# A graph-attention layer with routed experts on one NeuronCore: four of the sixteen units of expert weights split on GpSimd, and another order of a graph's step

## The chip, the cores and the metric

The kernel runs on one core of one Trainium2 chip. The metric is the device time of one execution in microseconds; of the kernel before, three timed runs are given with their median, and one further execution was taken by the hardware profiler.

## The reference, cut to what matters

Sixteen graphs of 512 nodes with 256 channels go through one attention layer over a shared adjacency mask, then through a layer with 8 experts, of which each node uses the best two.

```python
x = x + gnn(layernorm(x), W, a, beta, adj)
x = x + ffn(layernorm(x), Wg, bg, W1, b1, W2, b2)

def gnn(x, W, a, beta, mask):
    h = einsum('bnc,cf->bnf', x, W)
    s1, s2 = h @ a[:F], h @ a[F:]
    e = leaky_relu(s1[:, :, None] + s2[:, None, :], 0.2) * mask
    return elu(softmax(e, axis=2) @ h + beta * h)

def ffn(x, Wg, bg, W1, b1, W2, b2):
    logits = x @ Wg + bg
    vals, idx = top_k(logits, 2)
    weights = one_hot(idx) * softmax(vals)
    h = einsum('bsd,edf->bsef', x, W1) + b1
    a, g = split(h, 2)
    return sum_e(weights[e] * ((silu(a) * g)[e] @ W2[e] + b2[e]))
```

Expert weights: W1 is 8 x 256 x 1024, W2 is 8 x 512 x 256, in float32.

## The kernel before, in words

The work has two stages. In the **graph stage** `graph_steps` runs 20 steps; each step works on up to five graphs at different ages, `G[0]` (the newest: its projection h) to `G[4]` (the oldest: its gate, its choice of experts, its scattering). `G[1]` and `G[2]` are in attention, four tiles of 128 nodes each; `G[3]` gets its first residual, its second layernorm and its transposition. The step of every engine is a list written out by hand, one list in each engine's block, and an engine does its list in order; the engines meet at semaphores only. Steps 0 to 5 are unrolled, the steps up to 13 run in a loop of two, the rest are unrolled. In the **expert stage** 71 tiles of 256 rows each go through two matrix products.

TensorE (`pe`) transposes x (`transpose_x`), projects it (`project`, L769), transposes and multiplies attention tiles (`transpose_p`, `attend`, L801), and at the end of a step spreads s2 and transposes the normalised rows (`spread_s2`, `transpose_x1`). ScalarE (`sc`) empties PSUM (`evict_xT`, `evict_h` L997, `probs_t`), adds s1 (`plus_s1`, into `at_s`), takes exponentials (`probs`, `exp_z`), normalises (`normalise_x1`, into `xn2f`). VectorE (`ve`) does the leaky step (`leaky`, on `at_s`), mask and row maximum (`scores`, into `em`), `attended` (into `zb`), both residual sums (`residual`, `x1`), the statistics of both layernorms (`moments1` L1127, `moments2` L1337), `shift2` (into `nm`, L1323), `low_rows`, and the routing. GpSimd (`pool`) makes the mask at the start (L574), and in each step `rstd2` (ve, rs: L621, L624), `scaled_h` (beta times h into `zb`, L615), `rstd1` for the next graph (L561, L565), and eight `scatter` DMAs (L634), which write the rows of one graph to the experts' lists in memory. The step's list on GpSimd is in that order.

The expert products need the weights as two float16 parts, high and low, both scaled by 64. The weights come in 16 units, each 1024 columns of W1 and 512 of W2 on 128 partitions. SyncE loads a unit in float32 (`load_weights`, L434 and L435) into one of five staging places; four of them lie in the last units' own room in `w1h`/`w2h` and `w1l`/`w2l`, so a place is free again when the unit before in it is done (`SLOT`). `weights_high` on ScalarE writes the high part (L1029, L1030), `weights_low` on VectorE the low part (L1315, L1316):

```python
SPLIT = (0, 4, 7, 10, 13, 15, 16)
act_(w1h[:, u, :], w1, ACT.Copy, scale=SW).then_inc(whi_done, 1)
ve.scalar_tensor_tensor(w1l[:, u, :], w1, SW, w1h[:, u, :], ALU.mult, ALU.subtract)
```

`SPLIT` says which units a step treats: step 0 units 0 to 3, step 1 units 4 to 6, step 2 units 7 to 9, step 3 units 10 to 12, step 4 units 13 and 14, step 5 unit 15; `weight_units(G)[0:1]`, `[1:2]` and so on in the lists are their places within the step. GpSimd takes no part in it before.

Of the kernel before, what the change touches and what calls it, by code (L numbers as in the profile page):

```python
# [25 lines left out]
ALU = mybir.AluOpType  # L26
# [19 lines left out]
def build_gat_moe(nc, x, adj, gW, ga, gbeta, Wg, bg, W1, b1, W2, b2, out):  # L46
# [171 lines left out]
    with ExitStack() as ctx:  # L218
# [83 lines left out]
        wlo_done = sem("wlo_done")  # L302

# [108 lines left out]
        def _(sp):  # L412
# [127 lines left out]
        def _(pool):  # L540
# [76 lines left out]
            def rstd2(q, s):  # L617
# [6 lines left out]
                pool.tensor_tensor(rs2[:, :], ve2[:, :], halfs[:, :], ALU.pow).then_inc(rs2_done, 1)  # L624

# [38 lines left out]
        def _(pe):  # L664
            def step(G):
# [244 lines left out]
        def _(sc):  # L910
# [4 lines left out]
            def step(G):  # L915
                if G[1]:
                    plus_s1(G[1], 1)
                for u in weight_units(G)[0:1]:
                    weights_high(u)
                if m := tile_at(G, 0, 2):  # L920
                    probs_t(*m)
                if m := tile_at(G, 0, 1):
                    probs(*m)
                if G[1]:
                    plus_s1(G[1], 2)
                if G[0]:
                    evict_xT(*G[0])
                if m := tile_at(G, 1, 1):
                    probs(*m)
                for u in weight_units(G)[1:2]:  # L930
                    weights_high(u)
                if m := tile_at(G, 1, 2):
                    probs_t(*m)
                if G[1]:
                    plus_s1(G[1], 3)
                if G[4]:
                    gap_exp(*G[4])
                if m := tile_at(G, 2, 1):
                    probs(*m)
# [4 lines left out]
                if G[0]:
# [615 lines left out]
```

## Time and profile before

| what | us |
|---|---|
| median of three timed runs | 925.86 (925.75 to 926.89) |
| the profiled execution's own time | 924.24 |
| its span | 922.3 |
| TensorE busy | 845.0 (92%) |
| VectorE busy | 667.0 (72%) |
| ScalarE busy | 551.6 (60%) |
| GpSimd busy | 443.2 (48%) |

All rows come from the one profiled execution. Times in a timeline are microseconds from the start of the span. PE is TensorE, PEld its weight loads, DVE VectorE, ACT ScalarE, POOL GpSimd, SP SyncE; a q behind a name is that engine's sequencer or queue. An entry in brackets is the idle time just ahead of an instruction and what ended it.

### The profile page before, as it was taken

How to read it: one execution, taken by the hardware profiler on the slowest of the kernel's cores; microseconds unless marked ns; L12 is line 12 of the kernel's file. 1: busy time of each engine (PE TensorE's matmuls, PEld its weight loads, DVE VectorE, ACT ScalarE, POOL GpSimd, SP SyncE). 2: the span in 40 equal slices, each digit the busy share in tenths (PEclk: the TensorE clock that was granted, in tenths of full speed). 3: DMA queues.
4: the chain of work that ended last, by engine and by line, in shares of the span. 5: the costliest groups of instructions: out<-in, count | busy, mean ns of one | idle time of the engine just before them, and what ended most of it. 6: DMA issues, size and time to landing. Idle time of an engine off the chain costs nothing.

```text
span 922.3 us, 28423 instructions
## 1 busy us (share of the span) xinstructions
PE 845.0 (92%) x6799; PEld 746.1 (81%) x6800; DVE 667.0 (72%) x2376; ACT 551.6 (60%) x1179; POOL 443.2 (48%) x373
## 2 busy tenths in 40 slices
PE   4688799989999839999999999999999999999994
PEld 3467688878888738888888888888888888888884
DVE  5899899989988955776666666666666666666663
ACT  4789688788778644455555555555555555555552
POOL 4322577777777765444444444433333333444444
PEclk9899999999999968999999999999999999999998
DMA  8932544334433344645554444454555454454543
GB/s 295 344 115 103 196 154 164 138 124 168 160 126 123 142 111 140 134 69 70 69 69 62 66 63 67 68 69 64 68 68 70 69 69 69 69 69 63 68 63 37
DMA packets 137970, 98.07 MB, mean 106 GB/s; under 512 B 101136, under 2 KB 123984, under 8 KB 137808
## 3 DMA queue, kind: packets, MB, share of 16 engines
q1 hardware_dynamic: 110928, 61.75, 25.2%
q0 software_dynamic: 26592, 35.67, 23.2%
q8 instruction: 14, 0.23, 0.1%
q10 hardware_dynamic: 416, 0.26, 0.1%
q14 instruction: 20, 0.16, 0.1%
HBM read 32.33 MB, written 46.70 MB: 86 GB/s over the span
## 4 chain that ended last, share of the span: by engine, by line
PE 62%; POOL 14%; issue 9%; DVE 7%; ACT 3%; DMA 2%; SPq 2%; DVEq 1%; POOLq 0%; ACTq 0%
PE bank L726 38%; PE bank L872 18%; POOL expert_rows L634 11%; PE bank L801 2%; PE bank L769 2%; DVE st L1127 1%; POOL rs L624 1%; DMA w2h<-in_L_ffn_W_dram 1%; PE bank L826 1%; DMA out_dram<-ys,tok 1%; ACT xn2f L1019 1%; POOL rs L565 1%; DVE at_s L1355 1%; DVE em L1367 1%; SPq L434 1%
## 5 line engine op out<-in xcount | busy, mean ns | idle before, releaser
L649 POOL DMA_INDIRECT out_dram<-ys,tok x142 | 220.9, 1556 | 332.6 <-DVE ys L1515 286.0
L726 PE MATMUL bank<-xsT,w1h 128*128 128x256 f16 x2272 | 342.4, 273 | 1.3 <-DVE act L1483 1.3
L726 PEld LDWEIGHTS bank<-xsT,w1h 128*128 x2272 | 222.8, 98 | 28.0 <-issue 1.6
L1074 ACT ACTIVATE sil<-bank,b1T 128x256 f32<-128x256 f32 x284 | 133.9, 474 | 176.9 <-PE bank L726 147.1
L1483 DVE SCALAR_TENSOR_TENSOR act<-bank,b1S,sil 128x256 f32<-128x256 f32 x284 | 136.4, 483 | 130.0 <-ACT sil L1074 112.7
L726 PE MATMUL bank<-xsT,w1l 128*128 128x256 f16 x1136 | 217.5, 273 | 0.0
L634 POOL DMA_INDIRECT expert_rows<-xn,slot x128 | 147.2, 1150 | 55.3 <-issue 46.9
L872 PE MATMUL bank<-w2h,ah 128*128 x568 | 154.8, 273 | 2.4 <-DVE al L1505 2.4
L872 PE MATMUL bank<-w2l,ah 128*128 x568 | 154.8, 273 | 0.0
L872 PE MATMUL bank<-w2h,al 128*128 x568 | 154.8, 273 | 0.0
L1086 ACT ACTIVATE ah<-act 128x256 f16<-128x256 f32 x284 | 116.6, 411 | 54.5 <-DVE act L1483 53.5
L801 PE MATMUL bank<-hs,pT 128*128 128x257 f32 x512 | 124.0, 385 | 6.2 <-DVE zb L1379 5.2
L1505 DVE SCALAR_TENSOR_TENSOR al<-act,ah 128x256 f16<-128x256 f32 x284 | 118.7, 418 | 12.1 <-ACT ah L1086 9.2
L726 PEld LDWEIGHTS bank<-xsT,w1l 128*128 x1136 | 111.5, 98 | 13.2
L801 PEld LDWEIGHTS bank<-hs,pT 128*128 128x128 f32 x512 | 93.5, 191 | 20.3 <-issue 6.7
L769 PE MATMUL bank<-wxc,xT 128*128 128x258 f32 x256 | 69.1, 416 | 29.4 <-ACT hs L997 20.5
L1095 ACT ACTIVATE ys<-bank,wout 128x256 f32<-128x256 f32 x142 | 65.3, 466 | 39.5 <-PE bank L872 39.5
L769 PEld LDWEIGHTS bank<-wxc,xT 128*128 128x128 f32 x256 | 49.5, 206 | 41.8 <-ACT hs L997 13.1
L1515 DVE SCALAR_TENSOR_TENSOR ys<-b2b,wrow,ys 128x256 f32<-128x256 f32 x142 | 62.6, 481 | 7.6 <-ACT ys L1095 2.6
L872 PEld LDWEIGHTS bank<-w2h,ah 128*128 128x128 f16 x568 | 55.6, 98 | 9.1 <-issue 2.7
L872 PEld LDWEIGHTS bank<-w2h,al 128*128 128x128 f16 x568 | 55.6, 98 | 6.4
L872 PEld LDWEIGHTS bank<-w2l,ah 128*128 128x128 f16 x568 | 55.6, 98 | 6.4
(155 smaller groups left out, 1057.0 us busy)
## 6 DMA issues: line engine op xcount, KB each, us to landing
xt<-in_x_dram SPq DMA_DIRECT2D x16, 512.0 KB, 4.3
xr<-in_x_dram SPq DMA_DIRECT2D x16, 512.0 KB, 3.3
out_dram<-xr SPq DMA_DIRECT2D x16, 512.0 KB
w1h<-in_L_ffn_W_dram SPq DMA_DIRECT2D x7, 512.0 KB, 8.1
w1l<-in_L_ffn_W_dram SPq DMA_DIRECT2D x7, 512.0 KB, 6.8
expert_rows<-pad SPq DMA_DIRECT2D x9, 260.0 KB
out_dram<-ys,tok POOLq DMA_INDIRECT x142, 3.8
expert_rows<-xn,slot POOLq DMA_INDIRECT x128, 2.7
```

What stands on the lines that cost most here:

```text
L634: pool.indirect_dma_start(out=rows_d, out_offset=bass.IndirectOffsetOnAxis(ap=slot[s][:, i:i + 1], axis=0), in_=xn2[s][:, i % NI, :], in_o ...
L649: pool.indirect_dma_start(out=acc_d, out_offset=bass.IndirectOffsetOnAxis(ap=tok[s][:, j:j + 1], axis=0), in_=ys[s][:, j, :], in_offset=No ...
L726: i_ = pe.matmul(o, w[:, e * KC + k, f:f + P], xsT[s][:, h * KC + k, :], start=(n_ == 0), stop=(n_ == 3 * KC - 1))
L769: i_ = pe.matmul(bank[3 + n % 2][:, 0:C + 2], xT[:, k, n * P:(n + 1) * P], wxc[:, k, :], start=(k == 0), stop=(k == KC - 1))
L801: i_ = pe.matmul(bank[7][:, 0:C + 1], pT[i % 2][:, j, :], hs[s][:, j, 2:C + 3], start=(j == 0), stop=(j == NI - 1))
L872: i_ = pe.matmul(bank[y_bank(s, j)][:, 0:C], a[s][:, k, j * P:(j + 1) * P], w[:, e * KF + k, :], start=(n_ == 0), stop=(n_ == 3 * KF - 1))
L1074: act_(sil[m % 2][:, :], bank[2 + m][:, 0:T], ACT.Silu, bias=b1T[:, bass.ds(e * MT + m, 1)], scale=1.0 / (SX * SW)).then_inc(sil_done, 1)
L1086: act_(ah[s][:, m, :], act[m % 2][:, :], ACT.Copy, scale=SA / (SX * SW)).then_inc(ah_done, 1)
L1095: act_(ys[s][:, j, :], bank[y_bank(s, j)][:, 0:C], ACT.Identity, scale=wout[s][:, j:j + 1]).then_inc(yb_done, 1)
L1483: ve.scalar_tensor_tensor(act[m % 2][:, :], bank[2 + m][:, T:2 * T], b1S[:, bass.ds(e * MT + FA + m, 1)], sil[m % 2][:, :], ALU.add, ALU.m ...
L1505: ve.scalar_tensor_tensor(al[s][:, m, :], act[m % 2][:, :], SA / (SX * SW), ah[s][:, m, :], ALU.mult, ALU.subtract).then_inc(al_done, 1)
L1515: ve.scalar_tensor_tensor(ys[s][:, j, :], b2b[:, bass.ds(e, 1), :][:, 0, :], wrow[s][:, j:j + 1], ys[s][:, j, :], ALU.mult, ALU.add).then_ ...
```

## The change

Units 3, 6, 9 and 12 (`GP_UNITS`) are no longer treated by ScalarE and VectorE. GpSimd scales both parts of the staged unit in place, copies them to float16, and subtracts the copy: six instructions a unit, with a semaphore `wsc_done` between them and `wlp_done` at the end. `low_until` replaces the waits on `wlo_done` by waits on both engines' counts. Beside this the lists of a step are reordered on ScalarE, VectorE and, for `bias_rows` and `first_hidden`, on TensorE.

```diff
+        GP_UNITS = (3, 6, 9, 12)
+
+        def low_until(eng, n):
+            m = len([u for u in GP_UNITS if u < n])
+            wait(eng, wlo_done, 2 * (n - m))
+            wait(eng, wlp_done, 2 * m)
...
             def load_weights(u):
                 v = max([v for v in range(u) if SLOT[v] == SLOT[u]], default=-1)
-                wait(sp, wlo_done, 2 * (v + 1))
+                low_until(sp, v + 1)
...
             def step(G):
+                for u in weight_units(G)[0:1]:
+                    weights_low(u)
                 if G[3]:
                     rstd2(*G[3])
+                for u in weight_units(G)[1:2]:
+                    weights_low(u)
                 if G[1]:
                     scaled_h(*G[1])
+                for u in weight_units(G)[2:3]:
+                    weights_low(u)
                 if next_graph(G) and G[1]:
                     rstd1(*next_graph(G))
...
+            def weights_low(u):
+                if u not in GP_UNITS:
+                    return
+                w1, w2 = staged(u)
+                if u >= NCH - 4:
+                    low_until(pool, u)
+                pool.wait_ge(w_in[SLOT[u]], 32 * loads_until(u))
+                if u >= NCH - 4:
+                    low_until(pool, u - 1 if u > NCH - 3 else u - 3)
+                pool.nop(nofuse=True)
+                m = GP_UNITS.index(u)
+                pool.tensor_scalar(w1, w1, SW, 1.0, ALU.mult, ALU.mult).then_inc(wsc_done, 1)
+                pool.tensor_scalar(w2, w2, SW, 1.0, ALU.mult, ALU.mult).then_inc(wsc_done, 1)
+                pool.wait_ge(wsc_done, 4 * m + 1)
+                pool.tensor_copy(w1h[:, u, :], w1).then_inc(wsc_done, 1)
+                pool.wait_ge(wsc_done, 4 * m + 2)
+                pool.tensor_copy(w2h[:, u * KC:(u + 1) * KC, :], w2).then_inc(wsc_done, 1)
+                pool.wait_ge(wsc_done, 4 * m + 3)
+                pool.tensor_tensor(w1l[:, u, :], w1, w1h[:, u, :], ALU.subtract).then_inc(wlp_done, 1)
+                pool.wait_ge(wsc_done, 4 * m + 4)
+                pool.tensor_tensor(w2l[:, u * KC:(u + 1) * KC, :], w2, w2h[:, u * KC:(u + 1) * KC, :], ALU.subtract).then_inc(wlp_done, 1)
...
             def weights_high(u):
+                if u in GP_UNITS:
+                    return
...
             def weights_low(u):
+                if u in GP_UNITS:
+                    return
                 w1, w2 = staged(u)
-                ve.wait_ge(whi_done, 2 * u + 2)
+                if u >= NCH - 2:
+                    low_until(ve, u)
+                ve.wait_ge(whi_done, 2 * (u + 1 - len([v for v in GP_UNITS if v < u])))
```

The lists, one line of each engine's as an example: on ScalarE `probs` and `probs_t` now open the step ahead of `plus_s1(G[1], 1)`; on VectorE `negate` and `leaky(G[1], 2)` stand ahead of the first unit, and `moments1` ahead of `negate(G[1], 2)`; on TensorE `bias_rows` stands ahead of `attend` in one late step.

How the instructions stand is shown at three places. In their names `xt`, `hs`, `zb`, `xn` with a number are the buffers of alternate graphs, and the names in square brackets are the semaphores an instruction waits for.

On GpSimd, around the `rstd1` of graph 2, before:

```order
L581 IOTA pad 128x2 [waits padc]
L615 TENSOR_SCALAR zb_106<-hs_104,betat 128x1024 [waits gnn_in,h_sb]
L561 TENSOR_SCALAR ve_121<-mv_118 128x4 [waits ln1_mv]
L565 TENSOR_TENSOR rs_123<-ve_121,halfs 128x4 [waits h_sb,ve1_done]
L615 TENSOR_SCALAR zb_107<-hs_105,betat 128x1024 [waits h_sb]
```

and in the change:

```order
L633 TENSOR_SCALAR zb_106<-hs_104,betat 128x1024 [waits h_sb]
L656 TENSOR_SCALAR w1l<-w1l 128x1024 [waits w_in2]
L657 TENSOR_SCALAR w2l<-w2l 128x512
L659 CAST w1h<-w1l 128x1024 [waits wsc_done]
L661 CAST w2h<-w2l 128x512 [waits wsc_done]
L663 TENSOR_TENSOR w1l<-w1l,w1h 128x1024 [waits wsc_done]
L665 TENSOR_TENSOR w2l<-w2l,w2h 128x512 [waits wsc_done]
L571 TENSOR_SCALAR ve_121<-mv_118 128x4 [waits ln1_mv]
L575 TENSOR_TENSOR rs_123<-ve_121,halfs 128x4 [waits h_sb,ve1_done]
```

Unit 6 (`w1l`, `w2l`, waiting for `w_in2`) stands between the first `scaled_h` and the `rstd1` of graph 2; unit 3 stands in the same way ahead of that `scaled_h`, and units 9 and 12 behind the next two.

On ScalarE in step 1, around units 4 and 5, before:

```order
L1039 ACTIVATE at_s_109<-bank,hs_104 128x512 [waits h_sb,s2_ps]
L1039 ACTIVATE at_s_110<-bank,hs_104 128x512 [waits h_sb,s2_ps]
L1029 ACTIVATE w1h<-w1h 128x1024 [waits w_in0]
L1030 ACTIVATE w2h<-w2h 128x512
L1039 ACTIVATE at_s_109<-bank,hs_104 128x512 [waits em_done,h_sb,s2_ps]
L979 ACTIVATE xT<-bank 128x512 [waits h_ps,t1_done] x2
L1046 ACTIVATE pb_113<-em_111,nmax 128x512 [waits nm_done]
L1029 ACTIVATE w1h<-w1h 128x1024 [waits w_in1]
L1030 ACTIVATE w2h<-w2h 128x512
L1039 ACTIVATE at_s_110<-bank,hs_104 128x512 [waits em_done,h_sb,s2_ps]
L1046 ACTIVATE pb_114<-em_112,nmax 128x512 [waits nm_done]
```

and in the change:

```order
L1082 ACTIVATE at_s_109<-bank,hs_104 128x512 [waits h_sb,s2_ps]
L1082 ACTIVATE at_s_110<-bank,hs_104 128x512 [waits h_sb,s2_ps]
L1082 ACTIVATE at_s_109<-bank,hs_104 128x512 [waits em_done,h_sb,s2_ps]
L1089 ACTIVATE pb_113<-em_111,nmax 128x512 [waits nm_done]
L1072 ACTIVATE w1h<-w1h 128x1024 [waits w_in0]
L1073 ACTIVATE w2h<-w2h 128x512
L1020 ACTIVATE xT<-bank 128x512 [waits h_ps,t1_done] x2
L1072 ACTIVATE w1h<-w1h 128x1024 [waits w_in1]
L1073 ACTIVATE w2h<-w2h 128x512
L1089 ACTIVATE pb_114<-em_112,nmax 128x512 [waits nm_done]
```

The third `plus_s1` (`at_s`, waiting for `em_done`) and the first `probs` (`pb`) moved ahead of unit 4 (`w1h`, the first of these), and the two evictions of h (`hs_105`) follow directly where unit 6's copies were.

On VectorE at the same place, from the first `leaky` of graph 0 on, before:

```order
L1355 SCALAR_TENSOR_TENSOR at_s_109<-at_s_109 128x512 [waits a_done]
L1367 ISA em_111,rmax<-at_s_109,mask 128x512 [waits lr_done,masked]
L1367 ISA rmax 128x1
L1386 TENSOR_SCALAR nmax<-rmax 128x1 [waits em_done]
L1355 SCALAR_TENSOR_TENSOR at_s_110<-at_s_110 128x512 [waits a_done]
L1367 ISA em_112,rmax<-at_s_110,mask 128x512 [waits lr_done,masked]
L1367 ISA rmax 128x1
L1315 SCALAR_TENSOR_TENSOR w1l<-w1h 128x1024 [waits whi_done]
L1316 SCALAR_TENSOR_TENSOR w2l<-w2h 128x512
L1386 TENSOR_SCALAR nmax<-rmax 128x1 [waits em_done]
L1355 SCALAR_TENSOR_TENSOR at_s_109<-at_s_109 128x512 [waits a_done]
L1367 ISA em_111,rmax<-at_s_109,mask 128x512 [waits p_done,lr_done,masked]
```

and in the change:

```order
L1402 SCALAR_TENSOR_TENSOR at_s_109<-at_s_109 128x512 [waits a_done]
L1414 ISA em_111,rmax<-at_s_109,mask 128x512 [waits lr_done,masked]
L1414 ISA rmax 128x1
L1433 TENSOR_SCALAR nmax<-rmax 128x1 [waits em_done]
L1402 SCALAR_TENSOR_TENSOR at_s_110<-at_s_110 128x512 [waits a_done]
L1414 ISA em_112,rmax<-at_s_110,mask 128x512 [waits lr_done,masked]
L1414 ISA rmax 128x1
L1433 TENSOR_SCALAR nmax<-rmax 128x1 [waits em_done]
L1402 SCALAR_TENSOR_TENSOR at_s_109<-at_s_109 128x512 [waits a_done]
L1362 SCALAR_TENSOR_TENSOR w1l<-w1h 128x1024 [waits whi_done]
L1363 SCALAR_TENSOR_TENSOR w2l<-w2h 128x512
```

The third `leaky` moved ahead of unit 4, and the third `scores` (`em_111` again) now comes behind that unit; further on, the moments of graph 2 come directly behind unit 5.

## Rows read from the trace of the kernel before

**Rows 1.** The page's chain of waits: by engine, and by line
```profile
PE 62%; POOL 14%; issue 9%; DVE 7%; ACT 3%; DMA 2%; SPq 2%; DVEq 1%; POOLq 0%; ACTq 0%
PE bank L726 38%; PE bank L872 18%; POOL expert_rows L634 11%; PE bank L801 2%; PE bank L769 2%; DVE st L1127 1%; POOL rs L624 1%; DMA w2h<-in_L_ffn_W_dram 1%; PE bank L826 1%; DMA out_dram<-ys,tok 1%; ACT xn2f L1019 1%; POOL rs L565 1%; DVE at_s L1355 1%; DVE em L1367 1%; SPq L434 1%
```

**Rows 2.** Timeline of GpSimd, one steady step: start, length, line, operation, idle before
```profile
219.70 0.45 POOL L621 TENSOR_SCALAR ve<-mv 128x4 f32<-128x4 f32 x1
220.24 1.04 POOL L624 TENSOR_TENSOR rs<-ve,halfs 128x4 f32<-128x4 f32 x1
...
225.88 1.89 POOL L634 DMA_INDIRECT expert_rows<-xn,slot  x1 [0.52 <-issue]
...
237.56 0.45 POOL L621 TENSOR_SCALAR ve<-mv 128x4 f32<-128x4 f32 x1
```

**Rows 3.** Timeline of VectorE at the same place
```profile
221.31 0.16 DVE L1323 SCALAR_TENSOR_TENSOR nm<-mv,rs 128x4 f32<-128x4 f32 x1 [1.21 <-POOL rs L624]
...
221.54 1.41 DVE L1127 BATCH_NORM_STATS2 st<-xt 128x6 f32<-128x256 f32 x4
```

**Rows 4.** Stretches: length; busy PE, PEld, DVE, ACT, POOL; PEclk, DMA share, GB/s
```profile
20.04:36.05 16.01, 7.29 (x35) 5.82 (x35) 13.54 (x30) 10.72 (x17) 4.64 (x5) 0.79 0.88 312
36.05:51.39 15.34, 13.96 (x74) 11.37 (x72) 14.05 (x39) 13.91 (x26) 3.48 (x3) 1.00 0.77 270
51.39:70.74 19.35, 15.69 (x85) 12.39 (x82) 19.00 (x52) 15.63 (x29) 4.66 (x5) 1.00 0.28 102
70.74:92.64 21.90, 18.16 (x105) 15.74 (x105) 21.59 (x69) 19.71 (x36) 5.74 (x5) 0.92 0.29 108
```

**Rows 5.** Timeline of GpSimd at the first scatter
```profile
102.03 1.24 POOL L634 DMA_INDIRECT expert_rows<-xn,slot  x1 [5.48 <-issue]
```

**Rows 6.** Timeline of VectorE: one unit of weights and what follows it
```profile
74.11 1.21 DVE L1315 SCALAR_TENSOR_TENSOR w1l<-w1h 128x1024 f16<-128x1024 f32 x1
75.25 0.68 DVE L1316 SCALAR_TENSOR_TENSOR w2l<-w2h 128x512 f16<-128x512 f32 x1
75.85 1.21 DVE L1309 SCALAR_TENSOR_TENSOR xr<-zb,xr 128x1024 f32<-128x1024 f32 x1
```

**Rows 7.** Timelines of ScalarE and of VectorE at unit 4
```profile
28.85 1.06 ACT L1029 ACTIVATE w1h<-w1h 128x1024 f16<-128x1024 f32 x1 [4.54 <-DMA w2h<-in_L_ffn_W_dram]
...
30.53 1.23 DVE L1315 SCALAR_TENSOR_TENSOR w1l<-w1h 128x1024 f16<-128x1024 f32 x1 [1.37 <-ACT w2h L1030]
```

**Rows 8.** Lines L615 and L574 of GpSimd: lengths in ns, least, median, most
```profile
L615 POOL TENSOR_SCALAR zb<-hs,betat x16: 1123/1127/1672, 25.3 to 308.9; 128x1024 f32<-128x1024 f32 x16
...
L574 POOL TENSOR_SCALAR mask<-xr x4: 1104/1426/2076, 13.6 to 17.5; 128x512 f32<-128x512 f32 x4
```

**Rows 9.** Timelines of GpSimd and of VectorE where both use large tiles
```profile
40.92 1.12 POOL L615 TENSOR_SCALAR zb<-hs,betat 128x1024 f32<-128x1024 f32 x1
...
67.26 1.13 POOL L615 TENSOR_SCALAR zb<-hs,betat 128x1024 f32<-128x1024 f32 x1
...
26.13 1.35 DVE L1367 CUSTOM_DVE_ANT_0 em<-at_s,mask 128x512 f32<-128x512 f32 x1 [0.17 <-DVE at_s L1355]
...
63.59 0.69 DVE L1367 CUSTOM_DVE_ANT_0 em<-at_s,mask 128x512 f32<-128x512 f32 x1 [0.17 <-DVE at_s L1355]
...
67.47 1.45 DVE L1367 CUSTOM_DVE_ANT_0 em<-at_s,mask 128x512 f32<-128x512 f32 x1
...
89.98 2.07 DVE L1315 SCALAR_TENSOR_TENSOR w1l<-wst,w1h 128x1024 f16<-128x1024 f32 x1
...
309.03 1.53 DVE L1355 SCALAR_TENSOR_TENSOR at_s<-at_s 128x512 f32<-128x512 f32 x1
```

**Rows 10.** Timelines of SyncE (load 7) and ScalarE (unit 7, first eviction of graph 2)
```profile
28.27 0.46 SPq L434 DMA_DIRECT2D w1l<-in_L_ffn_W_dram  x1
...
42.56 1.05 ACT L1029 ACTIVATE w1h<-w1l 128x1024 f16<-128x1024 f32 x1
...
51.85 0.51 ACT L997 ACTIVATE hs<-bank,rs 128x258 f32<-128x258 f32 x1
```

More of the change, by code:

```diff
@@ L596, in step @@
                     scatter(*G[4], 2)
+                for u in weight_units(G)[3:4]:
+                    weights_low(u)
                 if G[4]:
@@ L677, in step @@
                     gate(G[4], 3)
+                if routed(G, BA):
+                    bias_rows()
+                if G[0]:
+                    transpose_x(G[0])
                 if routed(G, HA):
                     first_hidden(range(FA // 2))
-                if G[0]:
-                    transpose_x(G[0])
                 if m := tile_at(G, 1, 3):
@@ L915, in step @@
             def step(G):
+                if m := tile_at(G, 0, 1):
+                    probs(*m)
+                if m := tile_at(G, 0, 2):
+                    probs_t(*m)
                 if G[1]:
                     plus_s1(G[1], 1)
+                if G[1]:
+                    plus_s1(G[1], 2)
+                if m := tile_at(G, 1, 1):
+                    probs(*m)
                 for u in weight_units(G)[0:1]:
                     weights_high(u)
[L920 removed]
+                if G[0]:
+                    evict_xT(*G[0])
+                for u in weight_units(G)[1:2]:
+                    weights_high(u)
+                if G[4]:
+                    gap_exp(*G[4])
+                if m := tile_at(G, 1, 2):
                     probs_t(*m)
[L922 removed]
+                if m := tile_at(G, 2, 1):
                     probs(*m)
                 if G[1]:
[L925 to L934, printed above, removed]
                     plus_s1(G[1], 3)
[L936 to L939, printed above, removed]
                 if G[3]:
                     normalise_x1(*G[3])
+                if G[0]:
+                    evict_h(*G[0], 0)
+                if G[0]:
+                    evict_h(*G[0], 1)
+                if m := tile_at(G, 2, 2):
+                    probs_t(*m)
                 for u in weight_units(G)[2:3]:
                     weights_high(u)
[L944 to L949 removed]
                 if G[3]:
                     rows_high(*G[3])
+                if G[0]:
+                    evict_h(*G[0], 2)
                 if G[2]:
@@ L1199, in step @@
                     weights_low(u)
-                if G[4] and late(G):
-                    slots(G[4])
+                if next_graph(G):
+                    moments1(*next_graph(G))
                 if G[1]:
                     negate(G[1], 2)
-                if next_graph(G):
-                    moments1(*next_graph(G))
                 if G[1]:
@@ L1209, in step @@
                     moments1_end(*next_graph(G))
+                if G[4] and late(G):
+                    slots(G[4])
+                for u in weight_units(G)[2:3]:
+                    weights_low(u)
                 if G[4] and not late(G):
@@ L1213, in step @@
                     attended(*m)
+                if G[4] and not late(G):
+                    slots(G[4])
                 if routed(G, BA):
                     full_tiles(1)
-                if G[4] and not late(G):
-                    slots(G[4])
                 if routed(G, BA):
@@ L1223, in step @@
                     scores(G[1], 3)
-                for u in weight_units(G)[2:3]:
-                    weights_low(u)
                 if G[2]:
```

31 lines of the change are left out of this document (12 added, 19 removed).

## The prediction

> **What bounds the kernel now.** I read the views in this order: the page's chain of waits, the stretch table, the timelines of GpSimd (POOL) and VectorE (DVE), then single lines. The chain shows TensorE's expert stage, over 56% of it on two matmul lines, and behind it GpSimd's scatters [rows 1]. The change leaves the expert stage alone, so only the graph stage can move the time, by making it end earlier or later.
>
> The graph stage has two regimes. In the steady one each step's eight scatters follow one another on GpSimd without a break, and one round is a closed loop: GpSimd ends graph b's scatters and computes rs2 (219.70 to 221.28), DVE can then issue nm and the moments of the next graph (221.31 to 222.95), GpSimd needs those for the next rs1, and only then scatters again (225.88); the next round begins at 237.56, so the loop takes 17.86 us [rows 2, 3]. The early regime, up to the first scatter at 102.03, is DVE's: from 51.39 to 70.74 it is busy 19.00 of 19.35 us and to 92.64 21.59 of 21.90, while TensorE has 15.69 and 18.16 there [rows 4]. I cut it at the moments of graphs 2, 3, 4 and 5, at 36.05, 51.39, 70.74 and 92.64. The first scatter follows after the rs1 that those last moments feed, and 5.48 us of idle [rows 5], which I leave as it is. So what the change moves at 92.64 is carried by the loop to the end, one for one.
>
> **The change, part by part.**
>
> *Work taken off DVE and ScalarE.* A unit costs DVE 1.74 us, from the start of its first subtraction at 74.11 to the instruction behind the second at 75.85 [rows 6]. ScalarE loses about 1.6 us a unit as well, but it is not what ends these stretches (13.91 of 15.34, 15.63 of 19.35, 19.71 of 21.90) [rows 4]; I price that at nothing. Unit 3 leaves step 0. There DVE waits for a transfer anyway: ScalarE takes unit 4 at 28.85 when its weights land, after 4.54 us idle, and DVE follows at 30.53 [rows 7]. Earlier work does not bring those weights earlier. What helps is the order: leaky 2 and the first tile's exp now stand ahead of that wait. After unit 4 (30.53 to 32.27) DVE has one more em (0.68), then unit 5, whose copy ScalarE ends at about 33.0 after xT; unit 5 ends near 34.9 instead of 36.05: a gain of 1.15 us in stretch 1. Unit 6 falls in stretch 2, unit 9 in stretch 3, unit 12 in stretch 4, 1.74 each. In stretch 2 TensorE itself is busy 13.96 of 15.34 us, so of unit 6's 1.74 only about 0.7 could be had. With no cost at all on the other side the change would give 1.15 + 0.7 + 1.74 + 1.74 = 5.3 us.
>
> *Work put on GpSimd.* Each unit is six instructions there instead of four on two engines: scale, copy and subtract, each over 1024 and over 512 columns. Scaling 1024 columns has a row: 1.13 us [rows 8]; 512 I take as 0.6, and copies as the same. No row shows GpSimd subtract two large tiles. From below the bound is the scaling, 1.13 and 0.6; from above the slowest rate that a large operation shows here undisturbed, the mask's 1.10 us for 512 strided columns, so 2.2 and 1.1 [rows 8]. I take the upper end, since a subtraction reads two tiles and the mask's strided read is the row with more reading to do. A unit is then 1.13 + 0.6 + 1.13 + 0.6 + 2.2 + 1.1 = 6.8 us (5.2 at the lower end).
>
> A price only for comparison: the Trainium skill, "GPSIMD Engine Reference", section "Performance versus the Vector engine", measures tensor_tensor at 1.96 times VectorE's time and says to keep elementwise work on VectorE. By that the subtractions would take 2.4 and 1.3 us (an estimate from that page), and the sum below would be +4.9 instead of +3.5.
>
> *What that does to DVE.* This is the term that decides. GpSimd and DVE stop each other: while GpSimd scales zb at 67.26, DVE's em takes 1.45 us instead of 0.69; the same operation at 26.13 takes 1.35, a subtraction of weights at 89.98 takes 2.07 instead of 1.22, and leaky at 309.03 takes 1.53 instead of about 0.68 [rows 9]. All four read two tiles of SBUF. The moments at 221.54, beside a scaling of zb too, keep their 1.41 us [rows 3]. Of the five scalings of zb not beside moments that I looked at, four cost DVE 0.66, 0.76, 0.85 and 0.85 us and one (40.92) nothing: 0.62 on average of 1.13, so some 0.5 us is covered by DVE instructions that do not collide. A stretch also has moments that cover one operation whole; I take 0.6 covered. A unit then stops DVE for 2 x 0.53 (scale and copy, 1024) + 0 (the 512 ones) + 1.6 + 0.5 = 3.2 us. It gives back 1.74.
>
> *The sum.* Stretch 1: unit 3 runs from 25.3 to about 33; DVE idles from about 27.3 to 30.5, so only the subtractions count, 1.6: -1.15 + 1.6 = +0.45. Stretch 2: GpSimd runs unit 6 from about 34.6 and unit 9 from about 45, so 1.85 units fall here. DVE's 14.05 - 1.74 + 1.85 x 3.2 = 18.2 against 15.34: +2.9. Stretch 3: -1.74 + 0.5 (end of unit 9) = -1.25. Stretch 4: unit 12 waits for DVE's unit 11 and runs about 71 to 79: -1.74 + 3.2 = +1.45. Together **+3.5 us**.
>
> *What else moves.* rs1 of graph 2 comes behind unit 6, at about 43 to 44; evict_h took it at 51.85, so it is covered by some 4 us even if GpSimd lags. Load 7 now waits for unit 3's GpSimd work: issued at about 33.5 instead of 28.27, landing near 41; ScalarE takes it at 42.56 in the old order, and later in the new one [rows 10]. SyncE's loads 8 and 9 and x of graph 3 are queued behind it; each has slack. In the steady loop DVE does the same instructions between rs2 and the next moments, and the scatters wait for the same things, so I price the order there at nothing; its cover is that loop, and ScalarE's swaps stay 0.3 us or more ahead of TensorE. bias_rows earlier in the last steps: nothing.
>
> **The rivals.** (1) *Stops are small* and DVE's relief wins. If the subtraction costs 1.13 and 0.6, a unit stops DVE for 1.6 us: -0.65, 0, -1.5, -0.1 = -2.3; with no stops -5.3. For it: four operations of six are short, and one scaling of five cost nothing. Against: four of five did, and DVE is busy 98% from 51.39. The point is 1.74 us a unit. Time: 920.6 to 923.6, middle 922.5. (2) *GpSimd falls behind*: DVE's back-to-back operations hold it off, unit 3 ends past 35, load 7 lands past 43, and ScalarE stands at unit 7 with xT of graph 2 queued behind it; each us late is a us of TensorE. With 3 us late 932.4. Against: 1.5 us or more of slack. (3) *Nothing measurable*: relief and stops cancel within 0.2%, about 1.85 us, what a measurement can tell apart here: 925.9. (4) *It acts elsewhere*: the new order lengthens or shortens the steady loop; 0.2 us in 11 rounds is 2 us either way. DVE reaches nm 1.2 us before rs2 [rows 3], which speaks against it.
>
> **How the numbers follow.** The sum is against the profiled execution, 924.24 us (span 922.3); +3.5 gives 927.7. The median of the three timed runs is 925.86, 1.6 above, so I put the same 3.5 on it: 929.4. Chances: forecast 0.45, rival 1 0.24, rival 2 0.11, rival 3 0.15, rival 4 0.05 shared by both signs. Ends of the price: no stops gives 920.6; every operation stopping DVE in full (6.8 a unit) gives +2.2 + 9.6 - 0.7 + 5.1 = +16, 942. The range 921.5 to 936.0 leaves out the two tails; the forecast's own is 927.8 to 933. Faster by over 0.2%: 0.25; within: 0.18; slower: 0.57.
>
> **What would show it.** In the new profile: em, leaky and the residual in 35 to 80 us at 1.3 to 2.5 us instead of 0.7 and 1.2, right beside GpSimd's scale, copy and subtract; subtraction near 2.2; the four moments near 36.5, 54.7, 72.8 and 96.2; steady round still 17.86; expert stage unchanged. The forecast is wrong if those DVE instructions keep their lengths, if the subtraction is near 1.1 us, or if the round changes. Rival 2 is right if ScalarE idles on a DMA ahead of unit 7.

## The result and the profile after

| what | before | after |
|---|---|---|
| median of 9 runs each | 925.75 us (923.59 to 927.65) | 927.76 us (926.84 to 929.14) |
| ratio | | 1.0025, 95% interval 1.0014 to 1.0036 |
| the profiled execution: time, span | 924.24, 922.3 | 927.76, 926.0 |
| DVE moments of graphs 2, 3, 4, 5 start | 36.05, 51.39, 70.74, 92.64 | 38.45, 58.73, 76.83, 99.56 |
| first scatter starts | 102.03 | 104.11 |
| first expert matmul starts | 348.54 | 351.63 |

The changed kernel is slower by 2.0 us in the medians and by 3.5 between the two profiled executions. The sign and the place were forecast. The last three rows of the table show that the total hides something: the graph stage is 6.9 us late at the moments of graph 5 and only 2.1 us late at the first scatter.

The page of the changed kernel: busy time of the engines, and the chain of waits by engine.

```profile
PE 844.7 (91%) x6799; PEld 746.3 (81%) x6800; DVE 674.2 (73%) x2368; ACT 546.4 (59%) x1171; POOL 480.2 (52%) x397
...
PE 60%; POOL 13%; DVE 11%; issue 9%; DMA 2%; SPq 2%; ACT 2%; DVEq 1%; POOLq 0%; ACTq 0%
```

DVE gave away 8 subtractions, about 7 us, and is yet busy 674.2 us instead of 667.0; its share of the chain went from 7% to 11% [rows 1]. The stretch table of the changed kernel, cut at the same four moments (columns as in [rows 4]):

```profile
20.01:38.45 18.44, 8.31 (x33) 6.99 (x34) 15.48 (x27) 9.40 (x17) 16.18 (x13) 0.63 0.81 278
38.45:58.73 20.28, 15.69 (x75) 12.96 (x74) 19.72 (x35) 12.60 (x22) 18.51 (x14) 0.92 0.59 205
58.73:76.83 18.10, 14.17 (x74) 11.21 (x73) 17.40 (x48) 13.90 (x24) 5.12 (x5) 1.00 0.29 102
76.83:99.56 22.73, 17.02 (x102) 14.23 (x102) 22.55 (x67) 17.46 (x32) 15.25 (x11) 1.00 0.29 105
```

Against [rows 4] the stretches changed by +2.4, +4.9, -1.25 and +0.8 us. The third has no unit on GpSimd and shows the relief alone. In the second DVE has 19.72 us of work where it had 14.05, with four instructions fewer. Timeline of GpSimd, unit 9 of the second stretch:

```profile
48.00 1.47 POOL L656 TENSOR_SCALAR w1h<-w1h 128x1024 f32<-128x1024 f32 x1
49.44 1.04 POOL L657 TENSOR_SCALAR w2h<-w2h 128x512 f32<-128x512 f32 x1
50.44 2.01 POOL L659 CAST w1h<-w1h 128x1024 f16<-128x1024 f32 x1
52.40 1.07 POOL L661 CAST w2h<-w2h 128x512 f16<-128x512 f32 x1
53.44 2.12 POOL L663 TENSOR_TENSOR w1l<-w1h 128x1024 f16<-128x1024 f32 x1
55.52 1.60 POOL L665 TENSOR_TENSOR w2l<-w2h 128x512 f16<-128x512 f32 x1
```

and VectorE beside its last four instructions:

```profile
49.93 1.63 DVE L1362 SCALAR_TENSOR_TENSOR w1l<-w1l,w1h 128x1024 f16<-128x1024 f32 x1
51.48 1.52 DVE L1363 SCALAR_TENSOR_TENSOR w2l<-w2l,w2h 128x512 f16<-128x512 f32 x1
52.92 0.15 DVE L1423 RECIPROCAL rinv<-bank 128x1 f32<-128x1 f32 x1
53.11 0.48 DVE L1426 SCALAR_TENSOR_TENSOR zb<-bank,rinv,zb 128x256 f32<-128x256 f32 x1
53.51 2.60 DVE L1414 CUSTOM_DVE_ANT_0 em<-at_s,mask 128x512 f32<-128x512 f32 x1
56.04 0.08 DVE L1414 DVE_READ_ACCUMULATOR2_ANT rmax<- 128x1 f32 x1
56.04 2.17 DVE L1362 SCALAR_TENSOR_TENSOR w1l<-w1h 128x1024 f16<-128x1024 f32 x1
```

Read by the ends of the instructions: the em that began at 53.51, just behind GpSimd's subtraction (53.44), ends at 56.11, 0.55 us after the subtraction's end at 55.56, where alone it takes 0.69 in all. The subtraction of 512 columns ends 1.0 us after em, and DVE's next instruction 1.1 us after that (2.17 long instead of 1.22). So each waits for the other's end in turn. `attended` (zb at 53.11), with one operand in PSUM and one in SBUF, keeps its 0.48 us. The Trainium skill, "SBUF — State Buffer", section "Summary: rules for kernel authors", has it so: a VectorE operation with two SBUF inputs and a GpSimd operation that reads SBUF exclude each other, and the second to issue blocks fully. The trace agrees: 0.55 and 1.1 us behind the other engine's end here, and 0.48 us unchanged for `attended`.

### The profile page after: what moved, and what is told of

Its sections match the earlier page's. It is cut to its first block, busy times and chain, and to the rows that moved or that the text cites. A ratio compares the mean times of both kernels' runs of the same rounds, so it can differ in the third digit from the quotient of the medians.

```text
span 926.0 us, 28442 instructions
## 1 busy us (share of the span) xinstructions
PE 844.7 (91%) x6799; PEld 746.3 (81%) x6800; DVE 674.2 (73%) x2368; ACT 546.4 (59%) x1171; POOL 480.2 (52%) x397
## 4 chain that ended last, share of the span: by engine, by line
PE 60%; POOL 13%; DVE 11%; issue 9%; DMA 2%; SPq 2%; ACT 2%; DVEq 1%; POOLq 0%; ACTq 0%
PE bank L767 38%; PE bank L913 18%; POOL expert_rows L675 10%; DVE st L1170 2%; PE bank L842 1%; POOL rs L642 1%; DMA w2h<-in_L_ffn_W_dram 1%; DVE w1l L1362 1%; DVE em L1414 1%; DMA out_dram<-ys,tok 1%; POOL rs L575 1%; PE bank L867 1%; DVE w2l L1363 1%; PE bank L810 1%; DVE at_s L1402 1%
## 5 line engine op out<-in xcount | busy, mean ns | idle before, releaser
L810 PE MATMUL bank<-wxc,xT 128*128 128x258 f32 x256 | 65.3, 399 | 28.1 <-ACT hs L1038 15.3
```

The source lines that it names most:

```text
L810: i_ = pe.matmul(bank[3 + n % 2][:, 0:C + 2], xT[:, k, n * P:(n + 1) * P], wxc[:, k, :], start=(k == 0), stop=(k == KC - 1))
```

## The experiments

All times are medians, with a ratio to the kernel before as it was measured beside them. Its own median was 925.65 for e1 to e4, 925.50 for e6 to e9 and 926.37 for e10 to e12, so kernels of different groups are compared by their ratios. "Moments" are DVE's `moments1` of graphs 2, 3, 4, 5.

| kernel | moments | idle, start of first scatter | time | ratio (95%) |
|---|---|---|---|---|
| e1_order_only | 34.94 51.51 73.19 96.75 | 3.50, 104.21 | 929.81 | 1.0038 (1.0025 to 1.0051) |
| e2_gp_only | 40.79 60.81 81.06 103.95 | 0.77, 108.42 | 931.07 | 1.0047 (1.0034 to 1.0061) |
| e3_b2_late | 36.06 51.40 70.74 92.90 | 3.65, 100.46 | 925.09 | 0.9992 (0.9983 to 1.0002) |
| e4_write_only | 35.60 50.87 68.98 88.92 | 0.78, 93.47 | 916.72 | 0.9906 (0.9893 to 0.9920) |
| e6_b2_step14 | 35.66 51.00 70.35 91.94 | 3.64, 99.49 | 924.43 | 0.9996 (0.9983 to 1.0009) |
| e7_order_places | 34.57 50.03 69.44 91.44 | 3.50, 98.92 | 925.06 | 0.9992 (0.9983 to 1.0002) |
| e8_fill32 | 35.73 51.06 70.41 92.56 | 0.76, 97.03 | 920.86 | 0.9955 (0.9937 to 0.9974) |
| e8_fill64 | 36.00 51.34 70.69 92.29 | 0.78, 96.78 | 920.43 | 0.9950 (0.9928 to 0.9972) |
| e9_order_places_fill32 | 35.47 50.94 70.33 92.34 | 0.76, 96.87 | 920.35 | 0.9946 (0.9928 to 0.9964) |
| e10_unit12 | 35.64 50.97 70.31 93.21 | 0.79, 97.71 | 922.52 | 0.9964 (0.9949 to 0.9978) |
| e11_no_subtract | 36.86 52.13 70.24 90.72 | 0.76, 95.26 | 919.53 | 0.9932 (0.9917 to 0.9948) |
| e12_best | 34.51 49.97 69.37 91.53 | 0.77, 96.06 | 920.47 | 0.9936 (0.9923 to 0.9950) |

### The two halves of the change apart

e1_order_only is the changed kernel without units on GpSimd:

```diff
-        GP_UNITS = (3, 6, 9, 12)
+        GP_UNITS = ()
```

> The changed kernel with no unit on GpSimd: only the new order of the lists. Theory (GpSimd's weight work stops VectorE): without it the moments of graphs 2 to 5 start near 34.9, 50.5, 70, 92 us, that is about 1 us ahead of the kernel before instead of 2.4 to 7 us behind. Where the first scatter then stands is told by the second theory: if the 5.48 us of idle ahead of it is an instruction fetch held up by the transfers issued just before, it stays near 5 us and the time is 924.5 to 926, ratio 0.999 to 1.000. Rival (the new order itself costs the 2 to 3 us): the moments stay late and the ratio stays at 1.002 to 1.003.

e2_gp_only keeps `GP_UNITS = (3, 6, 9, 12)` and puts the lists of TensorE, ScalarE and VectorE back in the order of before; on VectorE, for example:

```diff
-                if G[1]:
-                    leaky(G[1], 2)
                 for u in weight_units(G)[0:1]:
                     weights_low(u)
+                if G[1]:
+                    leaky(G[1], 2)
```

> The kernel before with the four units on GpSimd and the old order of the lists. Theory (stops): moments of graph 5 at 99 to 101 us as in the changed kernel or a little later, since the old order does less ahead of unit 4; ratio to before 1.002 to 1.005, provided the idle ahead of the first scatter is short, about 0.8 us, as in the changed kernel. Rival (the order makes the loss): moments of graph 5 near 93 and ratio at or under 1.000.

In the medians each half alone is slower than both together (1.0038 and 1.0047 against 1.0025), though the intervals touch: the changed kernel's ends at 1.0036, e1's begins at 1.0025 and e2's at 1.0034. With the old order the four units cost 11.3 us at the moments of graph 5 (103.95 against 92.64); the new order takes 4.4 of them back. Without units on GpSimd the same order costs 4.1 (96.75), where the theory of e1 had 92. The reason stands in e1's timeline of VectorE, at unit 6:

```profile
38.55 1.23 DVE L1362 SCALAR_TENSOR_TENSOR w1l<-w1l,w1h 128x1024 f16<-128x1024 f32 x1 [1.26 <-ACT w2h L1073]
```

The same wait stands ahead of units 9 and 12 (0.92 and 0.89 us). The third unit of a step is now asked for early on VectorE, before ScalarE has copied it; the third units of steps 1, 2 and 3 are exactly 6, 9 and 12, so the changed kernel never pays this.

At graph 5, though, e1 is 2.8 us ahead of the changed kernel (96.75 against 99.56). It loses that lead behind it: its first scatter has 3.50 us of idle where the changed kernel has 0.77, and from there to the first scatter of the third round e1 takes 37.9 us (104.21, 122.68, 142.10), the changed kernel 35.7 (104.11, 121.90, 139.84). One scatter of e1's first round lasts 2.74 us instead of 0.96; what lengthened it is not shown.

e7_order_places puts the third unit back at its old places in the new order, with no unit on GpSimd:

```diff
+                for u in weight_units(G)[2:3]:
+                    weights_high(u)
                 if G[0]:
                     evict_h(*G[0], 0)
...
-                for u in weight_units(G)[2:3]:
-                    weights_high(u)
...
-                for u in weight_units(G)[2:3]:
-                    weights_low(u)
...
+                for u in weight_units(G)[2:3]:
+                    weights_low(u)
```

> The new order with no unit on GpSimd, and with each step's third unit at its old places on ScalarE (ahead of the first eviction of h) and on VectorE (behind the fourth scores). It tells whether the order-only variant was slow (929.8 us) because VectorE waited for ScalarE's third unit in each step (1.26, 0.92 and 0.89 us seen), or because of the rest of the order. If the former: the moments of graph 5 start at 92 to 94.5 instead of 96.75 and the time is 924 to 927. If the rest of the order costs it, for example the transposition of x queued behind a weight unit and the second eviction ahead of probs_t: moments at 96 to 97 and 929 to 930.

The moments of graph 5 go from 96.75 to 91.44, 1.2 us ahead of the kernel before (1.5 from stretch 1, 0.3 of it lost later). What e1 lost at graph 5 was thus the third unit's place, and the rest of the order is no loss at DVE. Whether it is a gain is less sure, since one profiled execution can stand 1 us from another there (see e9 and e12 below). The time stays at 0.9992, with an interval that takes in 1.

### Is it the reading?

e4_write_only replaces each unit's six instructions on GpSimd by eight memsets of the same tiles. It leaves out the values of both parts of units 3, 6, 9 and 12, which are zero. `w1p` is the unit's low part.

```diff
-                pool.tensor_scalar(w1, w1, SW, 1.0, ALU.mult, ALU.mult).then_inc(wsc_done, 1)
+                pool.memset(w1, 0.0).then_inc(wsc_done, 1)
...
-                pool.tensor_tensor(w1l[:, u, :], w1, w1h[:, u, :], ALU.subtract).then_inc(wlp_done, 1)
+                pool.memset(w1, 0.0)
+                pool.memset(w1p, 0.0).then_inc(wlp_done, 1)
```

> The changed kernel, where GpSimd's six instructions a unit are replaced by memsets of the same tiles (eight, the two subtractions as two each), so that units 3, 6, 9 and 12 are zeros instead of weights: the work on GpSimd is about as long, but reads nothing. Theory (VectorE is stopped by GpSimd work that reads SBUF while VectorE reads two tiles): VectorE's em, leaky and subtractions are back at 0.68 and 1.2 us, and the moments of graph 5 start at 91 to 92 us, 7 to 8 us earlier than in the changed kernel. If writes stop it as well: em and leaky stay at 1.3 to 2.6 us beside the memsets and the moments stay near 97 to 99. The whole time depends on the first scatter's idle: 0.8 us gives 921 to 923, 5.5 us gives 925 to 926.

Timeline of VectorE in this kernel, an em while GpSimd is in memsets from 25.26 to 30.7, and the one at 32.40, while GpSimd scales zb (30.74, 2.65 us long):

```profile
26.09 0.69 DVE L1418 CUSTOM_DVE_ANT_0 em<-at_s,mask 128x512 f32<-128x512 f32 x1 [0.17 <-DVE at_s L1406]
...
32.40 1.53 DVE L1418 CUSTOM_DVE_ANT_0 em<-at_s,mask 128x512 f32<-128x512 f32 x1
```

Writing does not stop DVE, reading does. The moments of graph 5 stand at 88.92, 10.6 us ahead of the changed kernel; 91 to 92 was expected. This is also the relief (less work on DVE, and the order) by itself: -0.5, -0.1, -1.2 and -2.0 us by stretch against before, 3.7 together.

e11_no_subtract keeps scaling and copying and replaces only the subtractions. It leaves out the low parts of the four units, which are zero.

```diff
-                pool.tensor_tensor(w1l[:, u, :], w1, w1h[:, u, :], ALU.subtract).then_inc(wlp_done, 1)
+                pool.memset(w1l[:, u, :], 0.0).then_inc(wlp_done, 1)
...
-                pool.tensor_tensor(w2l[:, u * KC:(u + 1) * KC, :], w2, w2h[:, u * KC:(u + 1) * KC, :], ALU.subtract).then_inc(wlp_done, 1)
+                pool.memset(w2l[:, u * KC:(u + 1) * KC, :], 0.0).then_inc(wlp_done, 1)
```

> The changed kernel with the two subtractions of each of the four units on GpSimd replaced by memsets of the low parts, so the low parts of these four units are zero and left out of the sums; scaling and the fp16 copies stay on GpSimd. With all of a unit's work replaced by writes (e4_write_only) the moments of graph 5 stood at 88.92, in the changed kernel at 99.56. Theory (DVE is stopped for as long as GpSimd's reading instructions last, and the subtractions, with two inputs each, are the longest: about 2.1 + 1.1 to 1.6 of a unit's 7 us): a half or more of the 10.6 us goes, moments of graph 5 at 92 to 95, time 919 to 922. Rival (a stop is a price per reading instruction or comes from scaling and copying as well as from the subtraction in the same measure): moments at 96 to 97.5, time 923 to 925.

More went than either theory said: the moments of graph 5 come to 90.72, and 8.8 of the 10.6 us are gone. The stretch table of e11, cut at its own moments:

```profile
20.07:36.86 16.79, 6.79 (x32) 5.62 (x33) 13.97 (x26) 9.66 (x16) 14.53 (x14) 0.70 0.87 308
36.86:52.13 15.27, 13.21 (x69) 10.79 (x68) 14.30 (x35) 11.29 (x19) 11.82 (x13) 1.00 0.70 255
52.13:70.24 18.11, 15.52 (x83) 12.38 (x81) 17.41 (x48) 15.22 (x27) 5.13 (x5) 1.00 0.33 112
70.24:90.72 20.48, 16.90 (x102) 14.24 (x102) 20.30 (x67) 17.46 (x32) 10.96 (x11) 1.00 0.32 116
```

and that of e4:

```profile
20.06:35.60 15.54, 5.55 (x22) 4.46 (x23) 11.94 (x27) 8.50 (x15) 13.28 (x17) 0.71 0.86 304
35.60:50.87 15.27, 14.73 (x75) 12.29 (x75) 12.47 (x35) 12.19 (x21) 11.04 (x17) 0.96 0.75 279
50.87:68.98 18.11, 15.86 (x85) 12.68 (x83) 17.41 (x48) 15.23 (x27) 4.72 (x5) 1.00 0.34 117
68.98:88.92 19.94, 17.41 (x106) 14.71 (x106) 19.76 (x66) 18.37 (x34) 11.32 (x13) 1.00 0.33 120
```

DVE's busy time over the four stretches is 61.6 us in e4, 66.0 in e11 and 75.2 in the changed kernel. So the stops are 13.6 us, 3.4 a unit: 1.1 from scaling and copying, 2.3 from the subtractions. They are uneven: by stretch 3.5, 7.2, 0 and 2.8 us. In the second stretch DVE works 1.8 us more in e11 than in e4 and the stretch is 15.27 us in both: there the stops from scaling and copying are free, and the subtractions pay for all the rest. That is why they account for more of the time (83%) than of the stops (68%).

### What became of the first scatter's idle time

In the kernel before, VectorE writes the last thing that the first scatter needs, and the scatter starts 5.9 us later. Timeline of VectorE of the kernel before:

```profile
95.99 0.16 DVE L1460 SCALAR_TENSOR_TENSOR slot<-ixf,rkr 128x8 int32<-128x8 f32 x1
```

The scatter stands at 102.03 with 5.48 us of idle and no releaser [rows 5]. In the changed kernel that idle is 0.77 us (timeline of GpSimd):

```profile
102.33 1.01 POOL L575 TENSOR_TENSOR rs<-ve,halfs 128x4 f32<-128x4 f32 x1
104.11 1.88 POOL L675 DMA_INDIRECT expert_rows<-xn,slot  x1 [0.77 <-issue]
```

The DMA view of the kernel before, 98 to 102 us (packets, MB, share of the engines), shows what moves in that time:

```profile
q1 hardware_dynamic: 267, 1.48, 89.9%
q8 instruction: 1, 0.02, 1.8%
q14 instruction: 2, 0.02, 1.0%
```

The data queue is busy 89.9% of the time: SyncE issues x, the last weights, the next x and the 1 MB of `b2b` between 92.25 and 94.5, and three transfers of instructions lie among them. Two theories: the idle is a transfer of instructions that comes late among the data, or it is something that the scatter itself needs. e3_b2_late takes the 1 MB out of step 5 and puts it behind all steps, and e6_b2_step14 puts it into step 14:

```diff
-                    if isinstance(b, int) and b == 5:
+                    if isinstance(b, int) and b == 14:
                         sp.dma_start(b2b[:, :, :], b2.rearrange("e c -> (e c)").partition_broadcast(P)).then_inc(b2_in, 16)
```

> The kernel before with one edit: the 1 MB load of b2b goes behind all steps of the graph stage on SyncE instead of into step 5. Theory of the idle ahead of the first scatter (GpSimd's instructions are fetched through the same DMA rings and wait behind 2.8 MB issued from 92.25 us on): with 1 MB less the idle falls from 5.48 to 2 to 4 us, the first scatter starts near 100, and the whole is 1.5 to 3 us faster, ratio 0.997 to 0.9985. Rival (the idle is a fixed cost of the first scatter, or a wait for another engine): it stays 5.5 us and the ratio is 1.000.

> The kernel before with the 1 MB load of b2b in step 14 instead of step 5. The variant behind all steps gained 1.57 us at the first scatter and lost about 0.9 us at the first expert tile, which stood behind the 1 MB. Fetch theory: first scatter near 100.5 again, and now the gain of about 1 us that the loop still had at its last rs2 stays: 924.3 to 925, ratio 0.9985 to 0.9995. Rival: ratio 1.000.

The idle shrinks by 1.8 us in both (3.65, 3.64) and stays. The load lengthens it and is not its cause. The time hardly moves, and both intervals take in 1. In e3 a part is lost again behind the late 1 MB: from the last rs2 on GpSimd (338.08) to the first expert matmul (348.46) pass 10.4 us, in the kernel before 9.5.

e8_fill32 moves every later instruction of GpSimd by 32 places without touching the rest, by writing a scratch tile in the setup; e8_fill64 does it with 64.

```diff
+    fill = sb("fill", [P, 64], F32)
...
+            for i in range(32):
+                pool.memset(fill[:, i:i + 1], 0.0)
```

> The kernel before with 32 tiny memsets, each to a column of its own, added on GpSimd in the setup, where it is idle: about 1.3 us of its time near 25 us, covered. Theory of the fetch (the 5.48 us of idle ahead of the first scatter is GpSimd waiting for its next instructions, behind the transfers just issued, and where that happens is fixed by the number of instructions ahead): with more instructions ahead the idle shrinks to about 0.8 us as in the changed kernel, the first scatter starts at 97 to 98 instead of 102.03, and the time falls by 3.5 to 4.7 us, ratio 0.995 to 0.9965. Rival (a wait for something else, or a fixed cost of a first scatter that the changed kernel avoids for another reason): the first scatter stays at 102 and the ratio at 1.000.

> The same with 64 memsets, to see whether the idle depends on how many instructions stand ahead. Fetch theory: about 0.8 us ahead of the first scatter again and ratio 0.995 to 0.9965, unless another waiting place then meets a fetch; rival: 5.48 us and 1.000.

Timeline of GpSimd of e8_fill32 at the first scatter:

```profile
95.27 1.01 POOL L566 TENSOR_TENSOR rs<-ve,halfs 128x4 f32<-128x4 f32 x1
97.03 1.89 POOL L637 DMA_INDIRECT expert_rows<-xn,slot  x1 [0.76 <-issue]
```

Nothing but 32 small memsets were added, the moments stand where they stood (92.56 and 92.64), SyncE issues the same transfers within 0.1 us, and the first scatter is 5.0 us earlier; so are the first expert matmul (344.45 for 348.54, 4.1 earlier) and the end (920.86). A transfer on the instruction queue q14 now shows between 28 and 30 us, where before had none, and none between 98 and 102. All kernels here that put 24 or more instructions on GpSimd ahead of the scatter (the changed one, e2, e4, e8 to e12) have 0.8 us of idle; all that put none have 3.5 us or more. The instruction queue tells the same apart: in the five kernels with the long idle (before, e1, e3, e6, e7) a transfer on q14 lies within it, and in the nine others none lies in the 2.5 us ahead of the first scatter.

For e1 and e7 the profile does name a releaser of the 3.50 us, DVE's `xn`. But e9, which is e7 with the memsets, starts its first scatter before that instruction:

```profile
98.92 1.88 POOL L675 DMA_INDIRECT expert_rows<-xn,slot  x1 [3.50 <-DVE xn L1396]
```

```profile
96.87 1.89 POOL L678 DMA_INDIRECT expert_rows<-xn,slot  x1 [0.76 <-issue]
97.64 1.21 DVE L1399 TENSOR_TENSOR xn<-xn2f,xn 128x1024 f16<-128x1024 f32 x1
```

The first line is e7's, the other two are e9's. So the scatter does not need that `xn`. That the idle was a wait for instructions is what all these rows fit; no row names the wait, so the last step stays an inference, and why it is 3.50 us in e1 and e7 and 5.48 before was not tested.

e9_order_places_fill32 is e7 with the same 32 memsets:

```diff
+            for i in range(32):
+                pool.memset(fill[:, i:i + 1], 0.0)
```

> The new order with no unit on GpSimd, the third units at their old places (that variant had its graph 5 moments at 91.44, 1.2 us ahead of before, and 3.50 us of idle ahead of the first scatter), and the 32 memsets. Fetch theory: idle 0.8 us, first scatter near 96.2, and 920.5 to 922.5 us, ratio 0.9945 to 0.9965, faster than both kernels. Rival: 925, ratio 0.999.

Its time falls on e8's (0.9946 against 0.9955). e7's lead at graph 5 is gone (92.34 against 91.44), but all of it is lost in stretch 1 (35.47 against 34.57), and not to the memsets: e12 below has them too, is the same program up to step 5, and stands at 34.51. ScalarE takes unit 4 at 29.62 in e9's profiled execution and at 28.65 in e12's (timelines of ScalarE, e9 first):

```profile
29.62 1.04 ACT L1075 ACTIVATE w1h<-w1h 128x1024 f16<-128x1024 f32 x1
```

```profile
28.65 1.06 ACT L1075 ACTIVATE w1h<-w1h 128x1024 f16<-128x1024 f32 x1 [0.46 <-DMA w2h<-in_L_ffn_W_dram]
```

So the moments of single profiled executions can differ by 1 us from stretch 1 alone. The stops above are not touched by this: unit 4 is taken at 28.98 in e4, 28.99 in e11 and 29.07 in the changed kernel.

### One unit alone, and the best of the parts

e10_unit12 is e8_fill32 with one unit of the four:

```diff
+        GP_UNITS = (12,)
```

> The order of before, 32 small memsets on GpSimd in the setup (so that the idle time ahead of the first scatter is gone, as in e8_fill32), and of the four units unit 12 alone on GpSimd. Clean base is e8_fill32: 920.86 us, DVE moments of graphs 2 to 5 at 35.73, 51.06, 70.41 and 92.56. Theory (each moved unit costs DVE more in stops beside GpSimd's reads of SBUF than the 1.7 us of subtractions that it saves): nothing moves up to graph 4, the moments of graph 5 start at 93.4 to 94.5, and the time is 922 to 923, ratio to before 0.996 to 0.998. Rival (the stops are what four units in a row make of each other, one unit alone is free or a gain): moments of graph 5 at 91 or before, time 919.5 or less.

Timeline of GpSimd in e10, the two subtractions:

```profile
74.57 3.10 POOL L666 TENSOR_TENSOR w1l<-w1h 128x1024 f16<-128x1024 f32 x1
77.65 2.13 POOL L668 TENSOR_TENSOR w2l<-w2h 128x512 f16<-128x512 f32 x1
```

and of VectorE beside them:

```profile
74.06 1.62 DVE L1355 SCALAR_TENSOR_TENSOR xr<-zb,xr 128x1024 f32<-128x1024 f32 x1
75.60 0.14 DVE L1436 TENSOR_SCALAR nmax<-rmax 128x1 f32<-128x1 f32 x1
75.67 3.09 DVE L1399 TENSOR_TENSOR xn<-xn2f,xn 128x1024 f16<-128x1024 f32 x1
```

Undisturbed, xn takes 1.21 us. Up to graph 4 nothing moves; the last stretch is 22.90 us against e8's 22.15, and the moments of graph 5 are 0.65 late, a little under the 0.8 to 1.9 that I expected. The time is within what was expected, but by the ratios only 0.9 us above e8's (0.9964 against 0.9955), and the intervals overlap. One unit alone, in the stretch where the relief was largest, is no gain and by the stretch's length a small loss; the rival, which had 91 or before and 919.5, falls.

e12_best is e9 with `b2b` at step 14:

```diff
-                    if isinstance(b, int) and b == 5:
+                    if isinstance(b, int) and b == 14:
```

> No unit on GpSimd, the new order with the third unit at its old places, 32 small memsets on GpSimd in the setup, and the second expert bias block b2b loaded at step 14 and no longer ahead of the first scatter. Theory (with the idle time ahead of the first scatter gone the load has nothing left to delay): within 0.1% of e9_order_places_fill32 (920.35), ratio to before 0.994 to 0.995. Rival (the 1 MB still delays some transfers of graph 5): 918.5 to 919.5, ratio 0.992 to 0.993, with the moments of graph 5 before 92.

The time stays with the theory (920.47 against 920.35). The moments of graph 5 come to 91.53, before 92 as the rival said, but not by its cause: the lead over e9 is there at graph 2 already (34.51 against 35.47), before the load's place can matter, and from graph 2 to graph 5 e12 takes 57.0 us and e9 56.9. e8, e9 and e12 are all about 5 us (0.45 to 0.65%) faster than the kernel before and some 7 us faster than the changed one, and cannot be told apart.

## Why the prediction was right, and where it was wrong

**The bound and the carrying over: right for the steady loop, not quite "one for one" ahead of it.** Nothing changed behind the graph stage. The round of eight scatters stays at 17.8 us (rs1 at 209.59, 227.39 and 245.21), and what is left at the first scatter reaches the end: against e8_fill32, which has the same short idle, the changed kernel is 7.0 us late at graph 5, 7.1 at the first scatter, 7.2 at the first expert matmul and 6.9 in the medians (6.5 by the two ratios). Against the kernel before it is 2.1 us late at the first scatter and 3.1 at the first expert matmul: the first two rounds of scatters take the kernel before 34.8 us (102.03, 118.50, 136.87) and the changed one 35.7.

**The price of a unit: right in size.** Predicted 3.2 us of stops for DVE (of which 2.1 from the subtractions, 1.06 from the rest); measured 3.4, 2.3 and 1.1. GpSimd's subtraction of 1024 columns took 2.12 us where nothing held it, against 2.2 taken; the estimate by the Trainium skill, "GPSIMD Engine Reference", section "Performance versus the Vector engine", was 2.4, so the measured ratio to VectorE's 1.22 us is 1.7 and not 1.96. What was not priced is that DVE holds GpSimd too: a unit lasts 8.7 to 9.3 us there, not 6.8.

**The relief: a term mis-sized.** Predicted -1.15, -0.7, -1.74, -1.74 = -5.3; e4 shows -0.5, -0.1, -1.2, -2.0 = -3.7. In stretch 1 DVE of e4 waits 3.08 us for ScalarE's unit 4 (its weights are not there before), and the em behind it is stopped by the scaling of zb (1.53 us); in stretch 2 TensorE was busy 14.73 of 15.27 us and DVE waited 1.77 us for one of its matmuls, so the cap was nearer than 0.7. Stretch 3 came out at the forecast -1.25 us by luck: the relief was 0.5 less than summed, and the 0.5 for the end of unit 9 fell into stretch 2.

**Where the stops fall: a term mis-sized.** "DVE idles from about 27.3 to 30.5, so only the subtractions count, 1.6": stretch 1 lost 2.9 to stops, 1.25 of it from scaling and copying (e11 against e4). In stretch 2 the stops cost 5.0, where the sum had 3.6 (+2.9 and the relief of 0.7); DVE's work there was put at 18.2 us and was 19.72. Together the stops cost 10.6 us at graph 5, not 8.8, and the net is +6.9, not +3.5.

**The step that failed: "5.48 us of idle, which I leave as it is".** I saw a gap without a releaser and carried it over as a constant. It is 0.77 us in the changed kernel, a gain of 4.7, and e8 shows that 32 instructions that do nothing for the result give it by themselves. So +6.9 - 4.7 leaves 2.2 at the first scatter, where 2.1 was measured. From the first scatter to the first expert matmul the kernel before takes 246.5 us, the changed one 247.5 (e8_fill32 247.4), so the expert stage starts 3.1 late; the span ends 3.7 late, and the medians differ by 2.0. Of the 1 us, 0.9 lies in the first two rounds, as said above: part of what the late first scatter cost the kernel before was won back there.

That the profiled executions differ by 3.5, just what was forecast, and the medians by 2.0, is therefore luck: the sum of two misses with opposite signs, not a measure of the working. Rival 1 (stops are small) falls with e4, e10 and e11. Rival 2 (GpSimd behind, ScalarE held at unit 7) did not come: SyncE issued load 7 at 34.02 (33.5 forecast), and ScalarE took the unit at 46.97 with no wait for a DMA. Rival 4's steady loop is unchanged, as the sum had it. The order acts in the early stage instead, and there the sum gave it only the gain of 1.15 us in stretch 1: the order alone costs 4.1 us at graph 5 (e1) and gains 4.4 together with the units (e2 against the changed kernel). Rival 3 was missed by little: 1.0025 lies just outside its 0.2%, and the interval reaches into it.

## What to carry to other kernels

Work moved from VectorE to GpSimd costs VectorE the time in which GpSimd reads SBUF beside its own two-operand instructions; compare that with the time it saves (here 3.4 against 1.74 us a unit) before anything else, and let GpSimd have only work that writes, or that stands beside instructions with an operand in PSUM. A gap that the profile gives no releaser for is not a constant: before a change that adds or removes instructions on its engine, ask what would move it, and on the chip move it alone with a few instructions that do nothing. And test an order and a division of labour apart as well as together; here each alone had the longer median, and at graph 5 the order that cost 4.1 us alone gained 4.4 with the units.

## What the runs showed of the hardware that was not expected

32 memsets of one column each on GpSimd, some 70 us ahead of the place, made the kernel 0.45% faster (0.9955, 0.9937 to 0.9974), by taking 4.7 us of idle from GpSimd at a moment when the data queue was busy 90% of the time; 64 did no more (0.9950). With 1 MB less in that queue the idle was 3.65 instead of 5.48 us.

Instructions of GpSimd grow by being held as those of VectorE do: the subtraction of 512 columns took 1.60 to 2.13 us, never the 1.1 that half of the 1024 columns' 2.12 would give, since in each of the four cases DVE was in a two-operand instruction when it came.
